# Expert tiles of a mixture-of-experts stage: 64 tiles at fixed addresses, 95 by numbers in registers

**Profiler page.** One profiled execution on the slowest core, in us unless ns is written; L12 is line 12 of the kernel. 1 busy time (PEld: TensorE's weight loads), 2 busy tenths in 40 slices (PEclk: granted clock), 3 DMA queues, 4 the chain that ended last, 5 costly groups with the idle time before them and its releaser, 6 DMA issues.

```text
span 904.8 us, 18292 instructions
## 1 busy us (share of the span) xinstructions
PE 702.5 (78%) x5255; PEld 455.8 (50%) x5255; DVE 559.8 (62%) x1571; ACT 476.5 (53%) x996; POOL 424.1 (47%) x523
## 2 busy tenths in 40 slices
PE   2788888888778879769599999960899999999400
PEld 1233333333334435434257777750788898889300
DVE  2678788887774546535237788772455565556276
ACT  2167777776666335336125433530577777777300
POOL 4434533343243245424002756675367777777400
PEclk8579999999999989889679999995799999999855
DMA  3654456444324366685323546543467776667597
GB/s 111 144 149 122 117 166 149 116 136 125 87 63 131 111 172 174 166 190 155 102 71 114 192 158 208 205 173 114 121 200 212 210 214 212 198 199 206 201 362 273
DMA packets 111848, 147.77 MB, mean 163 GB/s; under 512 B 19617, under 2 KB 97002, under 8 KB 110730
## 3 DMA queue, kind: packets, MB, share of 16 engines
q1 hardware_dynamic: 92250, 109.94, 43.1%
q0 software_dynamic: 16848, 34.44, 10.6%
q10 hardware_dynamic: 2656, 2.25, 0.7%
HBM read 95.60 MB, written 59.01 MB: 171 GB/s over the span
## 4 chain that ended last, share of the span: by engine, by line
PE 57%; DMA 16%; DVE 11%; issue 6%; SPq 3%; POOL 3%; ACT 3%; ACTq 0%; POOLq 0%; DVEq 0%
DMA step_region<-xs_d 7%; PE ps L772 7%; DVE weights_region L1432 6%; PE ps L1136 5%; PE ps L1118 5%; PE ps L707 4%; DMA step_region<-base_d 3%; PE ps L1025 3%; PE ps L1125 3%; PE ps L1053 3%; PE ps L788 3%; POOL xs_d L1888 2%; DMA step_region<-ka_parts 2%; PE ps L966 2%; PE ps L672 2%
## 5 line engine op out<-in xcount | busy, mean ns | idle before, releaser
L1901 POOL DMA_INDIRECT y_tok<-step_region x159 | 153.3, 964 | 72.0 <-issue 30.6
L1432 DVE TENSOR_REDUCE weights_region<-ps 128x2 f32<-128x512 f32 x256 | 164.1, 683 | 32.6 <-PE ps L707 32.0
L1205 ACT ACTIVATE weights_region<-ps 128x1024 f32<-128x1024 f32 x128 | 130.0, 1024 | 30.4 <-PE ps L751 29.3
L1888 POOL DMA_INDIRECT xs_d<-step_region x96 | 93.4, 973 | 95.4 <-issue 79.1
L1737 DVE COPY step_region<-ps 128x256 f32<-128x256 f32 x159 | 67.5, 425 | 100.0 <-PE ps L1125 92.3
L707 PE MATMUL ps<-weights_region 51*128 51x256 bf16 x512 | 92.8, 289 | 35.8 <-DVE weights_region L1432 20.1
L1118 PEld LDWEIGHTS ps<-weights_region,step_region 128*128 128x128 f32 x636 | 94.3, 193 | 12.5 <-issue 3.2
L1118 PE MATMUL ps<-weights_region,step_region 128*128 x636 | 99.0, 279 | 0.3 <-DVE step_region L1737 0.3
L1136 PE MATMUL ps<-weights_region,step_region 128*128 x318 | 97.1, 388 | 0.0
L1368 ACT ACTIVATE step_region<-ps,step_region 128x256 f32<-128x256 f32 x159 | 75.4, 474 | 27.3 <-PE ps L1136 26.9
L751 PE MATMUL ps<-weights_region 54*128 54x256 bf16 x512 | 86.0, 277 | 0.0
(11 more groups left out here) (226 smaller groups left out, 1381.5 us busy)
## 6 DMA issues: line engine op xcount, KB each, us to landing
step_region<-xs_d SPq DMA_DIRECT2D x159, 132.0 KB
step_region<-y_tok SPq DMA_DIRECT2D x16, 768.0 KB, 5.1
xs_d<-in_zeros SPq DMA_DIRECT2D x16, 528.0 KB, 4.0
weights_region<-in_w SPq DMA_DIRECT2D x16, 512.0 KB, 4.6
weights_region<-in_w SPq DMA_DIRECT2D x8, 1024.0 KB, 7.5
step_region<-x_d SPq DMA_DIRECT2D x16, 256.0 KB, 3.1
q_parts<-weights_region SPq DMA_DIRECT2D x24, 128.0 KB, 2.5
k_parts<-weights_region SPq DMA_DIRECT2D x24, 128.0 KB, 2.4
```

Source lines behind the costliest of these rows:

```text
L1205: act.activation(probs[:, u % 4, :, :, :].rearrange("p h c t -> p h (c t)"), ps[:, 2 + 2 * (u % 2):4 + 2 * (u % 2), :], ACT.Exp).then_inc( ...
L1432: dve.tensor_reduce(neg_max[:, b % 2, :, h], ps[:, h % 2, :].rearrange("p (c t) -> p c t", c=KC), AX.X, ALU.max, negate=True).then_inc(max ...
L1888: pool.indirect_dma_start(xs_d, bass.IndirectOffsetOnAxis(ap=send_to[:, k, b, j:j + 1], axis=0), x6[:, k, b, j, :], None).then_inc(c_sent[ ...
L1901: pool.indirect_dma_start(y_tok, bass.IndirectOffsetOnAxis(ap=store_to[:, k:k + 1], axis=0), y_sb[:, k, :], None).then_inc(d_out[k], 16)
```

**Old kernel.**

| | before |
|---|---|
| time, median of 3 runs (lowest, highest) | 907.91 us (905.54, 914.86) |
| profiled execution: its own time, its span | 906.59 us, 904.8 us |
| mean granted TensorE clock of the span | 0.901 |
| busy in the span: PE, DVE, ACT, POOL | 78%, 62%, 53%, 47% |
| HBM read, written | 95.60 MB, 59.01 MB |

**Reference program.**

```python
x = x + attn(cond(x, mask))               # x: (16, 128, 256)
z = cond2(x, mask)
x2d = z.reshape(-1, 256)                  # 2048 tokens
shared = relu2(x2d @ w_up_shared) @ w_down_shared
route_w = _route(x2d, gate_w, gate_bias)  # (2048, 64), 6 not zero in a row
h = einsum('th,ehi->tei', x2d, w1_experts)     # w1: (64, 256, 128)
a = relu2(h) * route_w[:, :, None]
routed = einsum('tei,eih->th', a, w2_experts)  # w2: (64, 128, 256)
out = x + (shared + routed).reshape(16, 128, 256)
```

**Patch.** The tiles are ordered anew. Tile t below 64 is the first 128 rows of expert t, at a fixed address and with fixed weights, whether or not the expert has so many rows. The other 95 tiles, for what lies beyond an expert's first 128 rows, go by the table as before: it has 96 columns (164 before), the packed words are 24 (41 before), and a matrix multiplication into the table is left out, an operation on VectorE added. SyncE issues the first eight row loads after the sort's scatters have landed and the first step of the table is done (`tabled` 1), not the last (`tabled` 3). There are 159 tiles as before.

```diff
@@ -54,12 +54,14 @@
 BIG = 3e38
 ROW_BIAS_C, ROW_MAX_C, K_AT = 32, 64, 32
 OUT_C = C + 2
-TILES = (B * C * TOP + E * 127) // 128
-LIST = TILES + 5
+CAPACITY = B * C
+STATIC = E
+MORE = (B * C * TOP - 1) // 128
+TILES = STATIC + MORE
 PACK = 4
+LIST = (MORE + PACK) // PACK * PACK
 WORDS = LIST // PACK
-CAPACITY = B * C
-MOST = CAPACITY // 128
+MOST = CAPACITY // 128 - 1
 ROW = T + 8
 AHEAD = 8
 ROUTE = 31
...
@@ -246,15 +248,16 @@
         first_tile, last_tile = step_region.carve([E, 1]), step_region.carve([E, 1])
         n_over, n_least = step_region.carve([E, 1]), step_region.carve([E, 1])
         up_to, here = step_region.carve([E, LIST]), step_region.carve([E, LIST])
-        repeated, valid = step_region.carve([E, LIST]), step_region.carve([128, LIST])
+        repeated, short = step_region.carve([E, LIST]), step_region.carve([E, LIST])
+        valid = step_region.carve([128, TILES])
         expert16, position16 = step_region.carve([E, LIST], BF16), step_region.carve([E, LIST], BF16)
-        bounds16 = step_region.carve([E, 2, LIST], BF16)
+        bounds16 = step_region.carve([E, LIST + E], BF16)
         position_rows = step_region.carve([1, LIST])
         expert_f = step_region.carve([1, LIST])
         pairs_f = step_region.carve([1, LIST])
         words = step_region.carve([1, WORDS], I32)
         tile_row = step_region.carve([1, LIST], I32)
-        keep, drop = step_region.carve([128, LIST], I32), step_region.carve([128, LIST], I32)
+        keep, drop = step_region.carve([128, TILES], I32), step_region.carve([128, TILES], I32)
         assert step_region.taken <= 9000, step_region.taken
 
...
@@ -612,30 +615,33 @@
             sp.wait_ge(c_base_out, 16 * PAIRS)
             for k in range(2):
                 sp.wait_ge(c_sent[k], 16 * PAIRS * TOP)
+            sp.wait_ge(tabled, 1)
+
+
+            first_rows = [sp.alloc_register(f"row{k}") for k in range(2)]
+
+            def find_row(t):
+                sp.reg_load(first_rows[t % 2], tile_row[0:1, t - STATIC:t - STATIC + 1])
+
+            def load_rows(t):
+                if t < STATIC:
+                    rows = xs_d[t * CAPACITY:t * CAPACITY + 128, :]
+                else:
+                    row = sp.snap(first_rows[t % 2], min_val=0, max_val=E * CAPACITY - 128)
+                    rows = xs_d[bass.ds(row, 128), :]
+                sp.dma_start(x_rows[:, t % AHEAD, :], rows).then_inc(d_rows[t % AHEAD], 16)
+
+            for t in range(AHEAD):
+                load_rows(t)
             sp.wait_ge(tabled, 3)
 
-
-            first_rows = [sp.alloc_register(f"row{k}") for k in range(2)]
-
-            def find_row(t, r):
-                sp.reg_load(first_rows[r % 2], tile_row[0:1, bass.ds(t, 1)])
-
-            def load_rows(t, r):
-                row = sp.snap(first_rows[r % 2], min_val=0, max_val=(E - 1) * CAPACITY + CAPACITY - 128)
-                sp.dma_start(x_rows[:, r % AHEAD, :], xs_d[bass.ds(row, 128), :]).then_inc(d_rows[r % AHEAD], 16)
-
-            find_row(0, 0)
-            for t in range(AHEAD):
-                find_row(t + 1, t + 1)
-                load_rows(t, t)
-
             def step(t, r):
-                if tile_there(t) and (not isinstance(t, int) or t + AHEAD < TILES):
-                    if not isinstance(t, int) or t + AHEAD + 1 < TILES:
-                        find_row(t + AHEAD + 1, r + 1)
+                if tile_there(t) and tile_there(t + AHEAD):
+                    if STATIC <= t + AHEAD + 1 < TILES:
+                        find_row(t + AHEAD + 1)
                     sp.wait_ge(d_to, t + 1)
                     sp.wait_ge(d_ysb, t + 1)
-                    load_rows(t + AHEAD, r)
+                    load_rows(t + AHEAD)
 
             tile_steps(step)
 
...
@@ -1092,9 +1098,7 @@
             pe.wait_ge(tabled, 2)
             pe.matmul(ps[0:1, TABLE, 0:LIST], ones16[0:E, 0:1], expert16[:, :], start=True, stop=True)
             pe.matmul(ps[0:1, TABLE, LIST:2 * LIST], ones16[0:E, 0:1], position16[:, :], start=True, stop=True)
-            pe.matmul(ps[0:1, TABLE, 2 * LIST:3 * LIST], ones16[0:E, 0:1], bounds16[:, 0, :], start=True, stop=True)
-            pe.matmul(ps[:, BOUNDS, 0:2 * LIST], ones16[0:E, :], bounds16[:, :, :].rearrange("e s t -> e (s t)"),
-                      start=True, stop=True).then_inc(counted, 1)
+            pe.matmul(ps[:, BOUNDS, 0:LIST + E], ones16[0:E, :], bounds16[:, :], start=True, stop=True).then_inc(counted, 1)
 
 
...
@@ -1104,20 +1108,25 @@
             packed = [pe.alloc_register(f"packed{k}") for k in range(WORDS)]
             found = [pe.alloc_register(f"found{k}") for k in range(4)]
 
-            def known(r):
-                return pe.snap(found[r % 4], min_val=0, max_val=E - 1)
+            def weights_of(w_all, t):
+                if t < STATIC:
+                    return w_all[:, t, :]
+                expert = pe.snap(found[t % 4], min_val=0, max_val=E - 1)
+                return w_all[:, bass.ds(expert, 1), :].rearrange("p e t -> p (e t)")
 
             def step(t, r):
                 if tile_there(t):
-                    pe.reg_alu(found[r % 4], packed[r // PACK], 6 * (r % PACK), ALU.logical_shift_right)
-                    pe.reg_alu(found[r % 4], found[r % 4], E - 1, ALU.bitwise_and)
+                    if t >= STATIC:
+                        n = t - STATIC
+                        pe.reg_alu(found[r % 4], packed[n // PACK], 6 * (n % PACK), ALU.logical_shift_right)
+                        pe.reg_alu(found[r % 4], found[r % 4], E - 1, ALU.bitwise_and)
                     pe.wait_ge(d_xt, t + 1)
                     if tile_there(t - 2):
                         pe.wait_ge(d_relu, t - 1)
+                    w1_of = weights_of(w1_all, t)
                     for c in range(KC):
                         mm = pe.matmul(ps[:, HIDDEN + r % 2, 0:128], x_turned[:, r % 2, c, :],
-                                       w1_all[:, bass.ds(known(r), 1), c * 128:(c + 1) * 128].rearrange("p e t -> p (e t)"),
-                                       start=c == 0, stop=c == KC - 1)
+                                       w1_of[:, c * 128:(c + 1) * 128], start=c == 0, stop=c == KC - 1)
                     mm.then_inc(d_h, 1)
                 if tile_there(t + 2):
                     pe.wait_ge(d_rows[(r + 2) % AHEAD], 16 * lap_of(t + 2, r + 2, AHEAD) + 16)
@@ -1133,7 +1142,7 @@
                     pe.wait_ge(d_htc, t - 1)
                     if tile_there(t - 4):
                         pe.wait_ge(d_ysb, t - 3)
-                    pe.matmul(ps[:, OUT + r % 2, 0:T], hidden_t[:, r % 2, :], w2_all[:, bass.ds(known(r - 2), 1), :].rearrange("p e t -> p (e t)"),
+                    pe.matmul(ps[:, OUT + r % 2, 0:T], hidden_t[:, r % 2, :], weights_of(w2_all, t - 2),
                               start=True, stop=True).then_inc(d_y, 1)
 
             for w in range(WORDS):
...
@@ -1688,8 +1697,8 @@
             dve.wait_ge(counted, 1)
             dve.tensor_copy(n_rows[:, :], ps[0:E, 3, 0:1]).then_inc(table_step, 1)
             dve.wait_ge(table_step, 1)
-            dve.tensor_scalar(n_over[:, :], n_rows[:, :], -128.0, 0.0, ALU.add, ALU.max)
-            dve.tensor_scalar(n_least[:, :], n_rows[:, :], 128.0, None, ALU.min)
+            dve.tensor_scalar(n_over[:, :], n_rows[:, :], -256.0, None, ALU.add)
+            dve.tensor_scalar(n_least[:, :], n_rows[:, :], 128.0, -128.0, ALU.min, ALU.add)
             dve.tensor_scalar(n_more[:, :], tile_rows[0:E, :], n_rows[:, :], None, ALU.is_lt).then_inc(table_step, 1)
             dve.wait_ge(table_step, 2)
             dve.tensor_reduce(n_tiles[:, :], n_more[:, :], AX.X, ALU.add).then_inc(table_step, 1)
@@ -1709,22 +1718,24 @@
             dve.wait_ge(table_step, 7)
             dve.tensor_scalar(repeated[:, :], position16[:, :], 128.0, n_over[:, :], ALU.mult, ALU.subtract).then_inc(table_step, 1)
             dve.wait_ge(table_step, 8)
-            dve.scalar_tensor_tensor(bounds16[:, 0, :], repeated[:, :], 0.0, here[:, :], ALU.max, ALU.mult)
-            dve.tensor_scalar(bounds16[:, 1, :], here[:, :], n_least[:, :], None, ALU.mult).then_inc(tabled, 1)
+            dve.tensor_scalar(short[:, :], repeated[:, :], 0.0, -128.0, ALU.max, ALU.add).then_inc(table_step, 1)
+            dve.wait_ge(table_step, 9)
+            dve.tensor_tensor(bounds16[:, 0:LIST], short[:, :], here[:, :], ALU.mult)
+            dve.tensor_scalar(bounds16[:, LIST:LIST + E], id16[0:E, 0:E], n_least[:, :], None, ALU.mult).then_inc(tabled, 1)
 
             dve.wait_ge(counted, 3)
             dve.tensor_copy(expert_f[:, :], ps[0:1, 4, 0:LIST])
-            dve.tensor_scalar(position_rows[:, :], ps[0:1, 4, LIST:2 * LIST], 128.0, None, ALU.mult)
-            dve.tensor_scalar(valid[:, :], ps[:, 0, 0:LIST], lane, None, ALU.is_le).then_inc(table_step, 1)
-            dve.wait_ge(table_step, 9)
-            dve.tensor_tensor(position_rows[:, :], position_rows[:, :], ps[0:1, 4, 2 * LIST:3 * LIST], ALU.subtract)
```

(22 more changed lines are left out.)

**Predicted.** The last stage, loading, multiplying and scattering 159 expert tiles, was taken to be bound by its late start, then by GpSimd. From 907.9 us, 6.3 for the start and 0.6 for stalls were subtracted: 901.0 us, between 896 and 905.5.

**After the run.** New time over old: 0.9896, so faster.

| | before | after |
|---|---|---|
| time, median of 20 runs (lowest, highest) | 908.86 us (903.42, 921.9) | 901.5 us (891.81, 906.17) |
| ratio of after to before, 95% interval | | 0.9896 (0.9867 to 0.9925) |
| profiled execution: its own time, its span | 906.59 us, 904.8 us | 897.17 us, 895.4 us |
| mean granted TensorE clock of the span | 0.901 | 0.904 |

What follows compares the result with a forecast made beforehand.

Steps and rivals of the forecast that it cites:

- The reads: TensorE's register reads ahead of its first tile: 24 words in place of 41, 0.38 us each, save 6.5 us.
- The table: Tile table between sort and tiles: being narrower, it makes TensorE ready a little sooner, with no figure given.
- The row loads: First row loads of the tile stage: with no number to fetch first, they may land about 0.7 us earlier.
- The sum of the start: Start of the tile stage: about 6.3 us earlier, on the path that sets the end.
- The pace: Tile stage: GpSimd's 1.26 us per scatter sets it; steady part gains nothing, perhaps one or two of 6.8 us stalls go.
- The way to end slower: First 64 row loads, one expert region apart: landing 2 us later each costs 0.25 us per tile, 16 us, giving 917.

**Why the prediction held.**

The main cause of the gain is the start of the tile stage: TensorE reads 24 words into registers ahead of its first tile, where it read 41, and each read costs it about 0.4 us. That is 5.7 of the 6.77 us by which its first transposes come sooner after the sort. It was predicted that the stage would begin 6.3 us earlier, that its pace would hardly change, and that the kernel would take 901.0 us (896 to 905.5); it took 901.5. The mechanism was right; two terms of the start were off in opposite directions. A change within 1% was given a chance of 0.73 and one over 1% faster 0.22; the interval of the ratio, 0.9867 to 0.9925, lies on both sides of that line.

- **The reads.** Before, TensorE's first transposes came 15.67 us after the table's last operation had ended, with an issue wait of 18.43 us ahead of them and the rows there for 5.80 us. With 24 words read in the otherwise unchanged kernel they came 5.74 us earlier; with 41 read in the changed kernel they came 6.41 us later, 16.3 us after the table, and the issue wait was back with 18.39 us. So 41 reads take 15.7 to 16.3 us, 0.38 to 0.40 each, as the prediction had worked out. But 24 take 9.9 us, 0.41 each, as some of the first are longer (up to 0.49 us, where the median is 0.30): the 17 fewer brought 5.7 us, not 6.5. By the Trainium skill, "DMA: Bandwidth & Descriptors", section "Latency and other measured facts", one tensor_load has a floor of about 600 ns, by which 41 would be an estimated 24.6 us; here the record of one is 0.30 us in the median, with the gap behind it 0.38 to 0.41 on average, and the measurement decides.
- **The table.** The prediction had TensorE ready "a little sooner" for the narrower table and gave that no figure. The table of 96 columns ended 5.4 us ahead of the last sort scatter, the one of 164 columns 4.2: 1.2 us. This makes up for the reads, and that the two errors cancel is luck.
- **The row loads.** They were to go out 0.7 us sooner, with no number to fetch first. From the last sort scatter to the first row load it is 2.55 us after the change, 3.60 before; with all 64 tiles addressed by registers again the start was 1.04 us later. The term was 0.35 us too small. That both would be ready at about the same time was right: TensorE's last read ends about 0.2 us before the row load lands, and the load is what now ends TensorE's wait.
- **The sum of the start.** 6.3 us were predicted, 6.77 measured. The reads alone give 5.7 of them; the last 1.0 needs both the earlier row loads and the earlier table, as TensorE waits for whichever is later. No run has the early row loads with the wide table, so that the table is needed for it is worked out from the traces and not shown by a run.
- **The pace.** GpSimd's scatters, 1.26 us each, were to set the pace. Fixed addresses were given nothing in the steady part, and one or two of the 6.8 us of stalls (the time beyond 158 steps of 1.26) were to go; 0.6 us were put into the sum. From GpSimd's first tile scatter to its last it took 205.92 us before, 204.77 after, and 205.02 with the addresses in registers again. Five profiles with the change's order of tiles lie between 203.8 and 206.0, so the 1.15 us are not told from none. That GpSimd's 1.26 us a tile set the pace was right: before the change only three of its 158 scatters started over 0.45 us after the one ahead had ended (2.25, 1.09 and 2.83 us), and with scatters of 64 rows, issued at 1.20 us, the stretch fell to 196.6 us, though that halved the writes too.
- **The way to end slower.** Loads from addresses one expert region apart, landing 2 us later each, would have taken the kernel to 917 us. They held the tiles up no more than before: TensorE's waits for row loads behind the first tile come to 6.4 us after (18.6 in all, 12.2 of them at the start), 7.6 before.

What stays open: the totals are too spread to show the parts. The kernels with one part undone or done alone (24 reads alone, addresses by registers again, 41 reads again) all lie near 0.9925, the change at 0.9896 and a repeat of it at 0.9882, and their intervals overlap. With the 41 reads back the pieces would have the time within about 1 us of before; the ratio of the totals says 0.9927 (0.9885 to 0.9969), the medians 904.65 us against 906.52. The shares stand on the pieces of single profiles, which agree in both directions. That the change takes 9.4 us by the ratio, 7.4 by the medians and 7.9 by the pieces lies within the interval, 6.8 to 12.1.

**What to carry to other kernels.**

A wait put down to issue, at the head of a stage whose data has landed, is a place to count register reads: here each stood in line ahead of the engine's first instruction, and the trace lists them by source line. Shortening the list pays until the next arrival, here the row load, takes over. Addresses that are known when the program is built saved work here on engines that had room, and that showed only at the start of the stage, as 1.04 us, since neither engine set the pace. To undo a part, look in the trace whether the part put back is in the program: reads that nothing used were not.

**What the runs showed of the hardware beyond that.**

The gap of 0.30 us between two scatters on GpSimd is not time in which it can do nothing else: a memset of 0.11 us fitted in, and the step stayed at 1.26 to 1.27 us. Halving the rows of a scatter took only 0.06 us from the 0.96 of its issue.

Much of the spread of the profiled executions arises far ahead of the change. TensorE stands idle for 6.5 us from about 434 to 441 us, and in that time its granted clock falls to half. The stretches after it (busy times of PE, PEld, DVE, ACT and POOL, granted clock, DMA share, GB/s), first in the kernel after:

```profile
450.00:460.00 10.00, 8.72 (x31) 3.94 (x32) 1.21 (x3) 2.27 (x4) 0.00 (x0) 0.67 0.20 49
460.00:470.00 10.00, 9.32 (x34) 7.09 (x33) 5.03 (x17) 0.86 (x2) 0.00 (x0) 0.67 0.29 113
```

and in the kernel with the 64 tiles addressed by registers again, whose code here is the same:

```profile
450.00:460.00 10.00, 8.25 (x24) 4.68 (x24) 1.20 (x2) 1.74 (x4) 0.00 (x0) 0.50 0.10 26
460.00:470.00 10.00, 9.21 (x24) 5.21 (x24) 2.32 (x6) 1.11 (x3) 0.00 (x0) 0.50 0.37 135
```

One is granted 0.67 of the clock on average, part of the time at 2.4 GHz, the other stays at 1.2 GHz, with TensorE busy for over 8 of each 10 us in both. From GpSimd's last addition ahead of this to its first sort scatter it is 52.5 us in the one and 56.7 in the other: 4 us, about half of what the change brings. The profiles part in two by this: with the change's code ahead of the tiles, the three granted about 0.67 in those 20 us reach the last sort scatter at 622.7 to 623.3 us, the two granted 0.50 do so at 631.3 and 631.4. What decides it these runs don't show.
